# Deformable convolution on one core: the four-corner blend as three two-operand operations, and the offset convolution with its weights held still

## Chip, core and metric

One core of one Trainium2 chip runs the whole program. The metric is the device time in microseconds (us) of one execution, lower is better; the median of the runs shown counts.

## What is computed

The input is x (2 images, 128 channels, 64 x 64 pixels). A layer normalisation over channels is followed by four deformable-convolution branches with 49, 1, 1 and 9 taps (60 taps in all), a pooled branch, a 1 x 1 fusion, and then a spectral mixer over the 4096 pixels as tokens. The part that matters here, cut from the reference:

```python
offset = conv2d(x, off_w, off_b, pad)
mask = 2.0 * sigmoid(conv2d(x, mod_w, mod_b, pad))
py = base_y + off[:, :, 0]
px = base_x + off[:, :, 1]
# bilinear sample of x at (py, px): four gathered corners, four weights
sampled = v00*(1-wy)*(1-wx) + v01*(1-wy)*wx + v10*wy*(1-wx) + v11*wy*wx
y = einsum('bckhw,ock->bohw', sampled * mask, reg_w)
```

For each pixel and tap the offset convolution gives three numbers (row, column, mask): 180 output columns in all. They become one row number into a table and four corner weights.

## The kernel before, in words

The function `stage_branches` does this part. The pixels of both images are cut into 16 groups (`NG`) of 512; a group is four tiles of 128 pixels, pixels on the partitions. A **step** is one tap of one group; there are 16 x 60 = 960 steps, and a step does this:

- GpSimd (POOL, line 441) issues four gathers, one for each tile: 128 table rows of 2 KB (all four corners, 512 numbers) into the buffer `G`, which has six slots (`RING`). The first gather of a step waits until the slot was blended six steps ago (`blended`).
- ScalarE (ACT, line 476) multiplies corner 0 by its weight in place (four operations).
- VectorE (DVE) multiplies corners 1 to 3 by theirs (line 582, 1536 numbers a partition) and then adds the four corners with a reduction whose innermost stride is 512 bytes (line 588, 2048 numbers in, 512 out), into one of three buffers `acc`.
- TensorE (PE) turns the four tiles (line 678), ACT copies them out of PSUM (line 484), and two steps later (`LAG`) PE contracts them with the tap's weights (line 690).

Beside the steps runs the work that makes the offsets of the next groups. `convolve` (line 666) holds the padded pixels of one tile still and lets up to 3 x 60 weight columns move: 49 products for a tile, spread over ten of every eleven steps. Its pixels come from `win`, seven copies shifted by a column each, loaded by SP in pieces of 256 bytes (line 341). At the twelfth step DVE waits for the tile's result (`om_done`) and turns it into row numbers and weights (`rows`, lines 544 to 559, and `weights`, 566 to 573); SP writes them to memory (line 345) and loads them again when their group starts (line 350). The first four tiles are convolved ahead of the first step. Each engine's program is written out by hand, step by step, so its order is fixed; engines meet through semaphores only.

Of the kernel before, what the change touches and what calls it, by code (L numbers as in the profile page):

```python
# [11 lines left out]
PAD = 3  # L12
# [5 lines left out]
RR = 10  # L18
# [200 lines left out]
def stage_branches(nc, x, xn, tables, wom, base_om, bias_om, row_off, regw, ident, eps6, om_dram, y_dram, ystats, xpart):  # L219

    ctx = ExitStack()
    with ctx:
# [6 lines left out]
        win = sb("win", [C, 7, RR + 1, W])  # L229
# [27 lines left out]
        ps_o = [ctx.enter_context(nc.psum_tensor(f"ps_o{h}", [128, 3, 128], F32)) for h in range(2)]  # L257
# [4 lines left out]
        rows_loaded = pair("rows_loaded")  # L262
# [10 lines left out]
        r_loaded = sem("r_loaded")  # L273
        gathered = [sem(f"gathered{s}") for s in range(RING)]
        first_corner = sem("first_corner")
        weighted = sem("weighted")
        blended = sem("blended")
# [24 lines left out]
        TILE_STEPS = 11  # L302
# [3 lines left out]
        block = ctx.enter_context(nc.Block())  # L306
# [3 lines left out]
        PAIRS = HP // 2  # L310
# [6 lines left out]
        def tile_at(n, late):  # L317
            m, i = divmod(n - late, TILE_STEPS)
            return m + AHEAD if i == 0 and 0 <= m < NTILE - AHEAD else None
# [5 lines left out]
        def rows_count(p):  # L325
            return sum(16 * (2 + (q % 5 == 0)) for q in range(p % 2, p + 1, 2))

        def om_tile(m):
            return om[0][:, m, :, :] if m < AHEAD else om_next[:, :, :]

        @block.sync
        def _(sp):
# [3 lines left out]
            def load_rows(p):  # L336
                b, q = divmod(p, PAIRS)
                s = 2 * (p % 5)
                for row, slot in ((0, s), (1, s + 1)) if s else ((0, s), (1, s + 1), (0, RR)):
                    src = bass.AP(tensor=xn[b].tensor, offset=(2 * q + row) * HP, ap=[[HP * HP, C], [1, 7], [1, W]])  # L340
                    sp.dma_start(win[:, :, slot, :], src).then_inc(rows_loaded[p % 2], 16)
# [6 lines left out]
            def load_om(g):  # L348
                sp.wait_ge(spilled, 16 * (4 * g + 4 - AHEAD))
                sp.wait_ge(blended, (g - 1) * TAPS + RING)  # L350
                sp.dma_start(om[g % 2][:].rearrange("p j a t -> p (j a t)"),
                             om_dram[g].rearrange("p j a t -> p (j a t)")).then_inc(om_loaded[g % 2], 16)
# [40 lines left out]
            om_at = {max((g - 1) * TAPS + 4, 4 * TILE_STEPS * g + 6): g for g in range(1, NG)}  # L393
            for t in range(1, AHEAD):
                sp.wait_ge(om_done, t)
                load_rows(t + 4)
            for n in range(NT + 5):
                g, k = divmod(n, TAPS)
                m = tile_at(n, 0) if n else AHEAD
                if m is not None:  # L400
                    sp.wait_ge(om_done, m)
                    b, t = divmod(m - 1, NTILE // 2)
                    for q in range(t, t + 1 if t < NTILE // 2 - 1 else PAIRS):
                        p = PAIRS * b + q + 5
                        if p < 2 * PAIRS:
                            if p == PAIRS:
                                sp.wait_ge(xn_stored, 16 * (2 + GI))
                            load_rows(p)
                m = tile_at(n, TILE_STEPS + 4)
# [26 lines left out]
        def _(pool):  # L436
# [12 lines left out]
            for n in range(RING, NT):  # L449
                g, k = divmod(n, TAPS)  # L450
                if k == 0:
                    pool.wait_ge(om_loaded[g % 2], 16 * ((g + 1) // 2))
                    if g == GI:
                        pool.wait_ge(table_written, 16 * 8 * GI)
# [5 lines left out]
        def _(act):  # L460
# [48 lines left out]
            for n in range(NT + LAG + 1):  # L509
# [9 lines left out]
                m = tile_at(n, TILE_STEPS + 2)  # L519
                if m is not None:  # L520
                    sigmoid(m)
                c = chunk_at(n, 2)
# [7 lines left out]
        def _(dve):  # L530
# [10 lines left out]
            def rows(m):  # L541
                st = Steps(dve, step, m * PER)
                dve.wait_ge(om_done, m + 1)
                st.then(nc.vector.tensor_tensor(P[:], ps_o[m % 2][:, :, 0:TAPS], base[:], ALU.add))  # L544
# [14 lines left out]
                st.then(nc.vector.tensor_copy(om_tile(m)[:, 0, :].bitcast(I32), row))  # L559
                assert st.n == ROW_STEPS  # L560

            def weights(m):
                st = Steps(dve, step, m * PER + ROW_STEPS)
                w = om_tile(m)
# [4 lines left out]
                for r in range(2):  # L569
                    last = nc.vector.tensor_tensor(w[:, 2 + 2 * r, :], a[:, r, :], fr[:, 1, :], ALU.mult)  # L570
                st.then(last)
                for r in range(2):
                    last = nc.vector.tensor_tensor(w[:, 1 + 2 * r, :], a[:, r, :], w[:, 2 + 2 * r, :], ALU.subtract)
# [4 lines left out]
            def blend(n):  # L578
                g, k = divmod(n, TAPS)
                corners = G[k % RING][:, :, :].rearrange("p j (c d) -> p j c d", c=4)  # L580
# [43 lines left out]
            for n in range(NT + 5):  # L624
# [3 lines left out]
                m = tile_at(n, TILE_STEPS + 1)  # L628
# [1132 lines left out]
```

## Time and profile before

| | |
|---|---|
| median of 3 runs | 7729.18 us (7715.97 to 7730.77) |
| the profiled execution, its own time | 7724.29 us |
| its span, first to last instruction | 7722.6 us |
| DVE busy | 6317.4 us (82%) |
| PE matmul busy | 5029.5 us (65%) |
| POOL busy | 4526.0 us (59%) |
| ACT busy | 2564.9 us (33%) |
| granted TensorE clock, mean | 0.862 of full speed |

Busy time counts instructions that execute; an engine that waits is idle. A group's row gives the line, the operation, its output and inputs, the count, the busy time and the mean of one; behind the bar stands the engine's idle time just ahead of it and what ended most of that.

### The profile page before, as it was taken

What the parts mean: (1) busy time and instruction counts of PE and PEld (TensorE: products, weight loads), DVE (VectorE), ACT (ScalarE), POOL (GpSimd) and SP (SyncE); (2) the same over time, 40 slices, a digit from 0 to 9 for tenths busy, and PEclk for the clock granted to TensorE, in tenths of its full rate; (3) what the DMA queues carried; (4) which work ended last, traced back from release to release, by engine and by line L of the source; (5) the groups of instructions that cost most, each with busy time, mean ns of one, the idle gap of its engine ahead of it and who ended that gap; (6) DMA issues with size and microseconds to landing.
All of it is one profiled execution on the core that took longest, in us unless ns stands there. A gap on an engine that the chain in (4) does not pass through costs nothing. (4 is left out here: it accounts for less than half of the span.)

```text
span 7722.6 us, 67577 instructions
## 1 busy us (share of the span) xinstructions
PE 5029.5 (65%) x19428; PEld 3225.0 (42%) x19428; DVE 6317.4 (82%) x4744; ACT 2564.9 (33%) x6392; POOL 4526.0 (59%) x4363
## 2 busy tenths in 40 slices
PE   3656666665665666665666555555555565899998
PEld 3434444443343434443444322222222222677777
DVE  2989989988898889888989899999999944566665
ACT  0323323232222222222223232332333243366664
POOL 1767667766676667666767677777777710122221
PEclk9888888888998889888988887778777777899999
DMA  6666666666666656665656566666666655555555
GB/s 200 183 186 192 186 186 190 193 178 169 177 193 170 178 170 183 172 176 163 200 162 192 168 182 189 187 192 182 187 183 194 185 193 193 179 152 148 146 152 175
DMA packets 705057, 1387.29 MB, mean 180 GB/s; under 512 B 227608, under 2 KB 385688, under 8 KB 703136
## 3 DMA queue, kind: packets, MB, share of 16 engines
q0 software_dynamic: 327680, 1044.66, 47.8%
q1 hardware_dynamic: 348784, 320.40, 13.6%
q10 hardware_dynamic: 28336, 19.10, 0.8%
q8 instruction: 126, 2.06, 0.1%
q14 instruction: 131, 1.07, 0.0%
HBM read 1268.08 MB, written 115.72 MB: 179 GB/s over the span
## 5 line engine op out<-in xcount | busy, mean ns | idle before, releaser
L441 POOL DMA_INDIRECT G<-table,om x3840 | 4255.6, 1108 | 1874.4 <-issue 1120.4
L588 DVE TENSOR_REDUCE acc<-G 128x512 f32<-128x2048 f32 x960 | 3517.2, 3664 | 247.7 <-issue 52.2
L690 PE MATMUL ps_y<-sT,R 128*128 128x512 f32 x3840 | 2276.5, 725 | 85.8 <-ACT sT L484 63.9
L678 PE MATMUL ps_t<-ident,acc 128*128 128x128 f32 x3840 | 755.2, 329 | 2302.0 <-DVE acc L588 1736.7
L484 ACT ACTIVATE sT<-ps_t 128x512 f32<-128x512 f32 x960 | 572.7, 597 | 3836.8 <-PE ps_y L690 2265.8
L582 DVE TENSOR_TENSOR G<-G,om 128x1536 f32<-128x1536 f32 x960 | 1678.5, 1748 | 13.8 <-DMA G<-table,om 3.7
L678 PEld LDWEIGHTS ps_t<-ident,acc 128*128 128x128 f32 x3840 | 490.6, 163 | 2805.6 <-DVE acc L588 2124.7
L476 ACT ACTIVATE G<-G,om 128x128 f32<-128x128 f32 x3840 | 1215.9, 391 | 7.7 <-DMA G<-table,om 7.6
L690 PEld LDWEIGHTS ps_y<-sT,R 128*128 128x128 f32 x3840 | 821.8, 237 | 733.2 <-issue 663.0
L666 PEld LDWEIGHTS ps_o<-wom,win 128*128 128x128 f32 x6272 | 956.0, 201 | 401.6 <-issue 395.7
L666 PE MATMUL ps_o<-wom,win 128*128 128x147 f32 (+1 forms) x6272 | 970.3, 303 | 68.1 <-issue 35.9
L1479 DVE TENSOR_TENSOR vl<-ps_v,vh 128x512 fp32r<-128x512 f32 x1024 | 657.2, 686 | 335.0 <-ACT vh L1428 335.0
L1413 POOL DMA_DIRECT2D ut<-spec_dram x512 | 263.4, 514 | 894.6 <-PE ps_v L1494 637.7
L1428 ACT ACTIVATE vh<-ps_v 128x512 fp32r<-128x512 f32 x1024 | 580.3, 596 | 299.6 <-PE ps_v L1494 273.1
L1517 PE MATMUL ps_yf<-vh,mh 128*128 128x512 f32 x1024 | 413.8, 404 | 0.0
L1517 PE MATMUL ps_yf<-vh,ml 128*128 128x512 f32 x1024 | 411.5, 402 | 0.0
L1517 PE MATMUL ps_yf<-vl,mh 128*128 128x512 f32 x1024 | 409.5, 400 | 0.0
L1494 PE MATMUL ps_v<-tt,ut 96*128 96x512 f32 x1024 | 367.9, 401 | 16.1 <-DMA tt<-kern_dram 9.8
L544 DVE TENSOR_TENSOR P<-ps_o,base 128x180 f32<-128x180 f32 x64 | 21.8, 341 | 365.7 <-remote 288.9
L1494 PEld LDWEIGHTS ps_v<-tt,ut 96*128 96x128 f32 x1024 | 194.9, 191 | 71.6 <-DMA ut<-spec_dram 19.6
L1517 PEld LDWEIGHTS ps_yf<-vh,mh 128*128 128x128 f32 x1024 | 194.1, 190 | 47.9
L1517 PEld LDWEIGHTS ps_yf<-vh,ml 128*128 128x128 f32 x1024 | 193.0, 188 | 50.2
(169 smaller groups left out, 1610.5 us busy)
## 6 DMA issues: line engine op xcount, KB each, us to landing
tt<-kern_dram SPq DMA_DIRECT2D x512, 192.0 KB, 3.4
G<-table,om POOLq DMA_INDIRECT x3840
win<-xn SPq DMA_DIRECT2D x154, 224.0 KB
y_dram<-yb SPq DMA_DIRECT2D x64, 512.0 KB
yin<-y_dram SPq DMA_DIRECT2D x16, 2048.0 KB, 8.4
ut<-spec_dram POOLq DMA_DIRECT2D x256, 96.0 KB, 3.4
spec_dram<-spec_hi SPq DMA_DIRECT2D x64, 256.0 KB, 2.6
ut<-spec_dram POOLq DMA_DIRECT2D x256, 48.0 KB, 3.0
```

The source lines that it names most:

```text
L441: pool.indirect_dma_start(G[k % RING][:, j, :], None, tables[g // GI], bass.IndirectOffsetOnAxis(ap=om[g % 2][:, j, 0, k:k + 1].bitcast(I3 ...
L476: last = nc.scalar.activation(G[k % RING][:, j, 0:C], G[k % RING][:, j, 0:C], ACT.Copy, scale=om[g % 2][:, j, 1, k:k + 1])
L484: nc.scalar.activation(sT[n % 2][:, :], ps_t[n % 2][:, :], ACT.Copy).then_inc(copied, 1)
L582: nc.vector.tensor_tensor(corners[:, :, 1:4, :], corners[:, :, 1:4, :], om[g % 2][:, :, 2:5, k:k + 1].to_broadcast([128, 4, 3, C]), ALU.mult)\
L588: nc.vector.tensor_reduce(acc[n % 3][:, :, :], corners.rearrange("p j c d -> p j d c"), AX.X, ALU.add)\
L666: last = nc.tensor.matmul(ps_o[m % 2][:, :, 0:columns(tap)], win[:, kx, s:s + 2, :].rearrange("c y x -> c (y x)"), wom[:, tap, :, 0:column ...
L678: last = nc.tensor.transpose(ps_t[n % 2][:, 128 * j:128 * j + 128], acc[n % 3][:, j, :], ident[:, :])
L690: last = nc.tensor.matmul(ps_y[:, half, :], R[:, k, 128 * half:128 * half + 128], sT[n % 2][:, :], start=(k == t0), stop=(k == ends[br] - 1))
L1428: nc.scalar.activation(vh[c][:, n, :, :], spread(ps_v[n % BANKS]), ACT.Copy).then_inc(v_high, 1)
L1479: nc.vector.tensor_tensor(vl[c][:, n, :, :], spread(ps_v[n % BANKS]), vh[c][:, n, :, :].bitcast(F32), ALU.subtract).then_inc(v_low, 1)
L1494: nc.tensor.matmul(ps_v[n % BANKS][:, :], ut[j][:, SRC[c][p], :], tt[j][:, :, :].rearrange("p r n -> p (r n)"), start=True, stop=True).the ...
L1517: last = nc.tensor.matmul(ps_y[q][:, :], m[:, c, k, :], v[c][:, :, k, :], start=(c == 0 and k == 0 and n == 0), stop=(c == 1 and k == KF - ...
```

## The change

In words:

- **Blend.** Multiplying corners 1 to 3, adding corners 2 and 3 onto 0 and 1 (1024 numbers), and adding the two halves (512 numbers) are now three SCALAR_TENSOR_TENSOR operations, each with two SBUF tensors as inputs and a constant 1.0. The reduction is gone. The weights lie in a tensor of their own, `omw`, so that an operand has two dimensions, and are loaded by a second transfer.
- **Offset convolution.** From group 1 on the weights are held still (128 columns, then 52) and 512 pixels move, out of one padded block per group (`xr`, 14 rows of 70): 98 products a group, spread over 52 steps (36 for group 1). ACT copies the result out (`copy_conv`), and eight transposes a group (`turn_conv`) bring pixels onto the partitions again. DVE's `rows` and `weights` of a group's four tiles then come within eight steps.
- **Start.** The first four tiles still use the old product, from 14 shifted rows that lie in the space of R's last 25 taps; those taps are loaded after the four tiles are convolved.

Core of the diff:

```diff
-        win = sb("win", [C, 7, RR + 1, W])
+        xr = [sb(f"xr{h}", [C, HR, HP]) for h in range(2)]
+        cT = sb("cT", [128, CH])
+        cT2 = sb("cT2", [REST, CH])
...
-        om = [sb(f"om{h}", [128, 4, 5, TAPS]) for h in range(2)]
+        om = [sb(f"om{h}", [128, 4, 2, TAPS]) for h in range(2)]
+        omw = [sb(f"omw{h}", [128, 4 * 3, TAPS]) for h in range(2)]
...
+        first_win = flat(R[:, WIN_TAP:TAPS, :])[:, 0:7 * HR * W].rearrange("c (k r x) -> c k r x", k=7, r=HR)
...
-        ps_o = [ctx.enter_context(nc.psum_tensor(f"ps_o{h}", [128, 3, 128], F32)) for h in range(2)]
+        ps_c = ctx.enter_context(nc.psum_tensor("ps_c", [128, CH], F32))
+        ps_c2 = ctx.enter_context(nc.psum_tensor("ps_c2", [REST, CH], F32))
+        ps_o = ctx.enter_context(nc.psum_tensor("ps_o", [128, 3 * TAPS], F32))
...
+        SPAN = [0, 36] + [52] * (NG - 2)
+        BEGIN = [0, 1] + [44 + 56 * i for i in range(NG - 2)]
...
-            for p in range(5):
-                load_rows(p)
-            sp.dma_start(R[:], regw).then_inc(r_loaded, 16)
+            for r in range(HR):
+                load_win(r)
+            sp.dma_start(R[:, 0:WIN_TAP, :], regw[:, 0:WIN_TAP, :]).then_inc(r_loaded[0], 16)
+            for gr in (1, 2):
+                load_xr(gr)
...
-            for t in range(1, AHEAD):
-                sp.wait_ge(om_done, t)
-                load_rows(t + 4)
+            sp.wait_ge(om_done, AHEAD)
+            sp.dma_start(R[:, WIN_TAP:TAPS, :], regw[:, WIN_TAP:TAPS, :]).then_inc(r_loaded[1], 16)
...
+            def copy_conv(gr):
+                act.wait_ge(convolved, gr)
+                if gr > 1:
+                    act.wait_ge(om_done, 4 * gr)
+                nc.scalar.activation(cT[:, :], ps_c[:, :], ACT.Copy)
+                nc.scalar.activation(cT2[:, :], ps_c2[:, :], ACT.Copy).then_inc(cT_copied, 1)
...
                 dve.wait_ge(gathered[k % RING], (n // RING) * 64 + 64)
-                nc.vector.tensor_tensor(corners[:, :, 1:4, :], corners[:, :, 1:4, :],
-                                        om[g % 2][:, :, 2:5, k:k + 1].to_broadcast([128, 4, 3, C]), ALU.mult)\
-                    .then_inc(weighted, 1)
-                dve.wait_ge(turned, n + 1)
+                nc.vector.scalar_tensor_tensor(part(1, 4), part(1, 4), 1.0,
+                                               omw[g % 2][:, :, k:k + 1].to_broadcast([128, 12, C])
+                                               .rearrange("p (j c) d -> p j c d", j=4),
+                                               ALU.mult, ALU.mult).then_inc(weighted, 1)
                 dve.wait_ge(first_corner, n + 1)
                 dve.wait_ge(weighted, n + 1)
-                nc.vector.tensor_reduce(acc[n % 3][:, :, :], corners.rearrange("p j c d -> p j d c"), AX.X, ALU.add)\
+                nc.vector.scalar_tensor_tensor(part(0, 2), part(2, 4), 1.0, part(0, 2), ALU.mult, ALU.add)\
+                    .then_inc(paired, 1)
+                dve.wait_ge(turned, n + 1)
+                dve.wait_ge(paired, n + 1)
+                nc.vector.scalar_tensor_tensor(acc[n % 3][:, :, :], whole(1), 1.0, whole(0), ALU.mult, ALU.add)\
                     .then_inc(blended, 1)
...
+            def convolve(gr, lo, hi):
...
+                for tap in range(lo, hi):
+                    ky, kx = divmod(tap, 7)
+                    rows = xr[gr % 2][:, ky:ky + 8, kx:kx + W]
+                    cols = wom[:, tap, :, :].rearrange("c a t -> c (a t)")
+                    nc.tensor.matmul(ps_c[:, :], cols[:, 0:128], rows, start=(tap == 0), stop=(tap == 48))
+                    last = nc.tensor.matmul(ps_c2[:, :], cols[:, 128:128 + REST], rows, start=(tap == 0), stop=(tap == 48))
...
+            def turn_conv(m):
+                gr, j = divmod(m, 4)
+                pe.wait_ge(cT_copied, gr)
+                pe.wait_ge(om_read, m + 1)
+                nc.tensor.transpose(ps_o[:, 0:128], cT[:, 128 * j:128 * j + 128], ident[:, :])
+                nc.tensor.transpose(ps_o[:, 128:128 + REST], cT2[:, 128 * j:128 * j + 128],
+                                    ident[0:REST, 0:REST]).then_inc(om_done, 1)
...
```

The order of instructions at three places. DVE in the steps of group 0 and later, around the weights of a tile, before (`a`, `sg`, `fr` and `om_next` belong to the offsets, `G` and `acc` to the step):

```order
L582 TENSOR_TENSOR G<-G,om 128x4x384
L588 TENSOR_REDUCE acc<-G 128x512
L566 SCALAR_TENSOR_TENSOR a<-sg,fr 128x60
L567 SCALAR_TENSOR_TENSOR a<-sg,a 128x60
L570 TENSOR_TENSOR om_next<-a,fr 128x60 x2
L573 TENSOR_TENSOR om_next<-a,om_next 128x60 x2
```

and now:

```order
L623 SCALAR_TENSOR_TENSOR G<-G,omw 128x4x384
L629 SCALAR_TENSOR_TENSOR G<-G 128x4x256
L633 SCALAR_TENSOR_TENSOR acc<-G 128x512
L606 SCALAR_TENSOR_TENSOR a<-sg,fr 128x60
L607 SCALAR_TENSOR_TENSOR a<-sg,a 128x60
L610 TENSOR_TENSOR om_next<-a,fr 128x60 x2
L613 TENSOR_TENSOR om_next<-a,om_next 128x60 x2
```

The step's second operation became two; the offsets' own operations are the same.

PE in two steps of a tile's convolution, before (`ps_t` the turned step, `ps_y` its contraction, `ps_o` the offsets):

```order
L666 MATMUL ps_o<-wom,win 128x3x49 x3
L666 MATMUL ps_o<-wom,win 128x3x60 x2
L678 MATMUL ps_t<-ident,acc 128x128 x4
L690 MATMUL ps_y<-sT,R 128x512 x2
L666 MATMUL ps_o<-wom,win 128x3x60
L666 MATMUL ps_o<-wom,win 128x3x49 x4
```

and now, where group 1's result is turned and group 2's convolution begins (`ps_c` stands for both `ps_c` and `ps_c2`):

```order
L733 MATMUL ps_o<-ident,cT 128x128
L734 MATMUL ps_o<-ident,cT 128x52
L742 MATMUL ps_t<-ident,acc 128x128 x4
L754 MATMUL ps_y<-sT,R 128x512 x2
L724 MATMUL ps_c<-xr,wom 128x512
L725 MATMUL ps_c<-xr,wom 52x512
```

About five short products a step became about two long ones.

SP ahead of the first step, before (`table` and the second `xn` are zeroed borders for image 1):

```order
L341 DMA win<-xn 128x7x64 x11
L381 DMA R<-in_regw 128x15360
L385 DMA table<-yb 67x1024 x2
L388 DMA table<-yb 63x1024 x2
L392 DMA xn<-xnp 128x210 x2
L341 DMA win<-xn 128x7x64 x9
```

and now (the shifted rows are the first `R<-xn`):

```order
L367 DMA R<-xn 128x7x64 x14
L418 DMA R<-in_regw 128x8960
L375 DMA xr<-xn 128x980 x2
L424 DMA table<-yb 67x1024 x2
L427 DMA table<-yb 63x1024 x2
L431 DMA xn<-xnp 128x210 x2
L433 DMA R<-in_regw 128x6400
```

All rows of the first four tiles now stand ahead of R, none behind the borders.

## Rows read from the trace of the kernel before

**Rows 1.** Busy time in the steps: window, length, busy us (count) of PE, PEld, DVE, ACT, POOL, clock, DMA share, GB/s

```profile
190.00:6255.00 6065.00, 3674.75 (x13622) 2190.14 (x13623) 5446.93 (x3118) 1779.77 (x5018) 4236.14 (x3820) 0.85 0.64 181
```

**Rows 2.** Costliest groups of the page, and line 588's first and last start

```profile
L441 POOL DMA_INDIRECT G<-table,om x3840 | 4255.6, 1108 | 1874.4 <-issue 1120.4
L588 DVE TENSOR_REDUCE acc<-G 128x512 f32<-128x2048 f32 x960 | 3517.2, 3664 | 247.7 <-issue 52.2
L582 DVE TENSOR_TENSOR G<-G,om 128x1536 f32<-128x1536 f32 x960 | 1678.5, 1748 | 13.8 <-DMA G<-table,om 3.7
...
L588 DVE TENSOR_REDUCE acc<-G x960: 3617/3664/3734, 192.5 to 6243.9; 128x512 f32<-128x2048 f32 x192
```

**Rows 3.** Timeline of one step late in the stage: start, us, instruction, [idle before]

```profile
5294.14 0.95 POOL L441 DMA_INDIRECT G<-table,om  x1 [0.30 <-issue]
5294.21 1.75 DVE L582 TENSOR_TENSOR G<-G,om 128x1536 f32<-128x1536 f32 x1
...
5295.39 1.39 POOL L441 DMA_INDIRECT G<-table,om  x1 [0.30 <-issue]
5296.09 3.66 DVE L588 TENSOR_REDUCE acc<-G 128x512 f32<-128x2048 f32 x1
5297.08 0.95 POOL L441 DMA_INDIRECT G<-table,om  x1 [0.30 <-issue]
```

**Rows 4.** What line 544 (the first operation on a tile's offsets) waited for

```profile
remote: 288.9, 36
PE ps_o L666: 76.9, 4
```

**Rows 5.** Timeline ahead of the first step

```profile
100.50 28.52 PE L666 MATMUL ps_o<-wom,win 128*128 128x180 f32 x196 [32.04 <-DMA win<-xn]
...
153.95 27.42 PE L666 MATMUL ps_o<-wom,win 128*128 128x180 f32 x196 [24.93 <-issue]
...
187.19 0.95 POOL L441 DMA_INDIRECT G<-table,om  x1 [6.54 <-DVEq L576]
...
190.59 1.76 DVE L582 TENSOR_TENSOR G<-G,om 128x1536 f32<-128x1536 f32 x1 [3.73 <-DMA G<-table,om]
```

**Rows 6.** Timeline: three gathers that meet a small DVE operation

```profile
272.84 0.28 DVE L555 TENSOR_TENSOR fr<-P,fl 128x120 f32<-128x120 f32 x1
272.91 1.03 POOL L441 DMA_INDIRECT G<-table,om  x1 [0.30 <-issue]
...
982.18 0.27 DVE L556 SCALAR_TENSOR_TENSOR a<-fl 128x60 f32<-128x60 f32 x1
982.20 0.95 POOL L441 DMA_INDIRECT G<-table,om  x1 [0.30 <-issue]
...
1066.45 0.22 DVE L567 SCALAR_TENSOR_TENSOR a<-sg,a 128x60 f32<-128x60 f32 x1
...
1066.56 0.95 POOL L441 DMA_INDIRECT G<-table,om  x1 [0.75 <-DVE acc L588]
```

**Rows 7.** Groups by line: the longest three-operand operation of the program, in the spectral stage

```profile
L1322 DVE SCALAR_TENSOR_TENSOR mw<-mr,wi,mw 128x1024 f32<-128x1024 f32 x12 | 15.4, 1285 | 0.4
```

**Rows 8.** Timeline of PE: one turn, and one contraction at either clock

```profile
2009.27 0.66 PE L678 MATMUL ps_t<-ident,acc 128*128 128x128 f32 x4 [3.35 <-DVE acc L588]
...
2009.76 1.88 PE L690 MATMUL ps_y<-sT,R 128*128 128x512 f32 x4
...
1843.43 3.62 PE L690 MATMUL ps_y<-sT,R 128*128 128x512 f32 x4
```

**Rows 9.** DMA queue of the gathers from 5000 to 6000 us: packets, MB, share of 16 engines

```profile
q0 software_dynamic: 54856, 179.78, 63.4%
```

**Rows 10.** Three windows in the columns of rows 1: steps with convolution, without, and after the steps

```profile
1600.00:2600.00 1000.00, 612.45 (x2554) 395.79 (x2555) 874.90 (x553) 279.35 (x794) 671.85 (x605) 0.87 0.63 178
...
5000.00:6000.00 1000.00, 568.28 (x1371) 256.64 (x1369) 925.24 (x368) 311.47 (x879) 742.85 (x686) 0.78 0.66 188
...
6800.00:7300.00 500.00, 500.00 (x2148) 399.49 (x2147) 335.48 (x523) 312.14 (x555) 131.66 (x256) 1.00 0.55 149
```

More of the change, by code:

```diff
@@ L17 @@
 GI = HW // CH
-RR = 10
+HR = CH // W + 2 * PAD
+REST = 3 * TAPS - 128
+WIN_TAP = 35
 NG = B * GI
@@ L305, in stage_branches @@
         X_FIRST, X_STEP = 14, 28
-        block = ctx.enter_context(nc.Block())
+        work = ExitStack()
+        block = work.enter_context(nc.Block())
         ends = [t0 + n for t0, n in BRANCHES]
@@ L315, in columns, with share_at, group_at, tile_at @@
             return TAPS if 2 <= ky <= 4 and 2 <= kx <= 4 else 49
-        def tile_at(n, late):
-            m, i = divmod(n - late, TILE_STEPS)
-            return m + AHEAD if i == 0 and 0 <= m < NTILE - AHEAD else None
+        SPAN = [0, 36] + [52] * (NG - 2)
+        BEGIN = [0, 1] + [44 + 56 * i for i in range(NG - 2)]
+        def share_at(n):
+            for gr in range(1, NG):
+                i = n - BEGIN[gr]
+                if 0 <= i < SPAN[gr]:
+                    return gr, 49 * i // SPAN[gr], 49 * (i + 1) // SPAN[gr]
+            return None
+        def group_at(n, late):
+            for gr in range(1, NG):
+                if n == BEGIN[gr] + SPAN[gr] + late:
+                    return gr
+            return None
+        def tile_at(n, late, step):
+            for gr in range(1, NG):
+                j, i = divmod(n - BEGIN[gr] - SPAN[gr] - late, step)
+                if i == 0 and 0 <= j < 4:
+                    return 4 * gr + j
+            return None
         def chunk_at(n, late):
@@ L323, in chunk_at, with plane @@
             return c if i == 0 and 0 <= c < GI else None
[L325 to L329, printed above, removed]
+        def plane(m, c):
+            if m >= AHEAD:
+                return om_next[:, c, :]
+            return om[0][:, m, c, :] if c < 2 else omw[0][:, 3 * m + c - 2, :]
         @block.sync
@@ L334, in _, with load_win, load_xr @@
                 sp.sem_inc(stored[h], 16)
[L336 to L341, printed above, removed]
+            def load_win(r):
+                src = bass.AP(tensor=xn[0].tensor, offset=r * HP, ap=[[HP * HP, C], [1, 7], [1, W]])
+                sp.dma_start(first_win[:, :, r, :], src).then_inc(win_loaded[r // 8], 16)
+            def load_xr(gr):
+                b, i = divmod(gr, GI)
+                if gr >= 3:
+                    sp.wait_ge(convolved, gr - 2)
+                if gr == GI:
+                    sp.wait_ge(xn_stored, 16 * (2 + GI))
+                sp.dma_start(flat(xr[gr % 2][:]), xn[b][:, 8 * i:8 * i + HR, :].rearrange("c y x -> c (y x)"))\
+                    .then_inc(xr_loaded[gr % 2], 16)
             def spill(m):
@@ L558, in rows @@
                     dve.wait_ge(spilled, 16 * (m - AHEAD))
-                st.then(nc.vector.tensor_copy(om_tile(m)[:, 0, :].bitcast(I32), row))
+                st.then(nc.vector.tensor_copy(plane(m, 0).bitcast(I32), row))
                 assert st.n == ROW_STEPS
@@ L664, in convolve @@
                     ky, kx = divmod(tap, 7)
[L665 to L667 removed]
+                    last = nc.tensor.matmul(out[:, :, 0:columns(tap)],
+                                            first_win[:, kx, 2 * m + ky:2 * m + ky + 2, :].rearrange("c y x -> c (y x)"),
                                             wom[:, tap, :, 0:columns(tap)], start=(tap == centre),
@@ L719, in _ @@
                     contract(n - LAG)
-                m, i = divmod(n, TILE_STEPS)
-                if m < NTILE - AHEAD and i:
-                    convolve(m + AHEAD, share(i - 1), share(i))
+                part = share_at(n)
+                if part is not None and part[1] < part[2]:
+                    convolve(*part)
+                m = tile_at(n, 3, 2)
+                if m is not None:
+                    turn_conv(m)
+                if n == WIN_TAP - 2:
+                    pe.wait_ge(r_loaded[1], 16)
                 c = chunk_at(n, 0)
@@ L730, in _ @@
                 contract(n)
+        work.close()
+        with nc.Block() as clearing:
+            @clearing.sync
+            def _(sp):
+                for s in [xn_turned, xn_copied, xn_summed, xn_stored, table_written, ln_step]:
+                    sp.sem_clear(s)
 def group_affine(dve, act_sem, st, sq, var, sd, a, b, gm, gamma, beta, ready, nc):
```

86 lines of the change are left out of this document (43 added, 43 removed).

## Prediction, made before the changed kernel ran

> **What bounds the kernel now.** I read the busy time by stage first, then the costliest groups, then one step as a timeline. In the stage of the steps DVE is busy 5446.93 of 6065 us, POOL 4236.14, PE 3674.75, ACT 1779.77 [rows 1]. Two DVE lines make nearly all of it: the reduction, 960 x 3.664 us, and the multiplication, 960 x 1.748 [rows 2]. The first step begins at 190.59 [rows 5] and the last reduction at 6243.9 [rows 2]; it ends 3.66 later, so the stage takes 6057 us, 6.31 a step. Of that 1.75 + 3.66 + 0.13 (the gap between the two) [rows 3] = 5.54 is the blend. The other 0.77 x 960 = 739 us is the small work on offsets (busy 5446.93 - 3517.2 - 1678.5 = 251.2) and waiting: 365.8 us at the first operation on a tile's offsets [rows 4] and part of the 247.7 ahead of the reduction [rows 2].
>
> POOL is next. In the step shown a free gather lasts 0.95 us and 0.30 passes before the next: 1.255, so four take **5.02 us**. But one gather there lasts 1.39: it starts at 5295.39, inside the multiplication (5294.21 to 5295.96), and ends 0.82 after the multiplication's end. The gather that starts inside the reduction, at 5297.08, lasts 0.95 [rows 3]. So a TENSOR_TENSOR with two SBUF inputs holds a gather, a reduction doesn't. The mean over all gathers, 1.108 [rows 2], is a mixture of both kinds.
>
> **The change, part by part.**
>
> *Blend on DVE.* Removed: 3.664 a step. Kept: the multiplication, 1536 numbers, under another name, 1.75. Added: an operation of 1024 numbers and one of 512. The nearest row is a three-operand operation of 1024 numbers in the spectral stage, 1.285 [rows 7]. From 1536 to 1024 numbers 0.463 us are saved, so 512 cost about 1.285 - 0.463 = 0.82. With three gaps of 0.13: 1.75 + 1.285 + 0.82 + 0.39 = 4.25 us, and with the small work (251.2 / 960 = 0.26) 4.51. That is below POOL's 5.02. DVE no longer sets the step if the gathers run freely.
>
> *Gathers.* Unchanged in number and bytes: 960 x 5.02 = **4819 us**, if the new operations don't hold them. This is the term that decides, and no row shows a gather that starts well inside a long SCALAR_TENSOR_TENSOR. The bounds are: never held (5.02), and held as by line 582 (rival A, 6.44). The nearest rows: with a small TENSOR_TENSOR at 272.84 the gather that starts 0.07 after it lasts 1.03; with a SCALAR_TENSOR_TENSOR at 1066.45 the gather that starts 0.11 after it lasts 0.95 [rows 6], as an undisturbed one, though only 0.11 of that operation was left and a hold could hide there. Against it: the SCALAR_TENSOR_TENSOR at 982.18, 0.02 ahead of a gather, took 0.27, against 0.22 in the other row [rows 6], so the two do meet. I take "not held", by the only row in which such an operation ran when a gather asked; the evidence is thin, and the chance below says so.
>
> The Trainium skill (SBUF — State Buffer, Who interferes with whom) states that a DVE instruction with two SBUF inputs contends with a GpSimd instruction that reads SBUF, whatever the operation's name; that speaks against this change. The trace agrees for TENSOR_TENSOR [rows 3]; by the rule all three new operations would hold gathers, and the time would be rival A's 7830 instead of 6630.
>
> *Small operations that still hold gathers.* The TENSOR_TENSOR among the offsets' operations remain ((0.08 for one) [rows 6]). Bounds: 0, and all small work, 251 us, as if POOL stood still in it. I take **100**, somewhat under the middle, since only part of them have two SBUF inputs.
>
> *Offset convolution on PE.* Removed: 49 products a tile. Added: 98 products of 512 moving pixels a group over 52 steps, 1.88 a step. A contraction is two products of 512 moving columns and takes 1.88 at the upper clock (2.4 GHz) and 3.62 at the lower (1.2) [rows 8], so one product is 0.94 or 1.81. A step of PE is then 0.66 (turn) + 1.88 + 1.77 = 4.31 at the upper clock, below 5.02; at the lower, 0.66 + 3.62 + 3.41 = 7.7, above. At the granted clock of the middle windows, 0.87, 4.31 becomes 4.95; at the 0.78 of the steps without convolution 5.53 [rows 10]. After the steps, where PE was busy all 500 us, it was granted 1.00 [rows 10]. PE, busy four fifths of a step, should see more of the upper level than now (612 of 1000 us at 0.87). Bounds: 0 and rival B's 390; I take **60**, near the lower end. Group 1's 36 steps need 2.72 products each, 0.66 + 1.88 + 2.56 = 5.1: 3 us, inside the 60.
>
> *Waits for offsets.* The waits at line 544, 288.9 us in 36 of them, 8.0 each, and 76.9 more [rows 4], lie now on DVE, the bound. Afterwards DVE has slack and the wait covers only its own queue: the blends behind it, then PE's turn and POOL, which waits only for a slot blended six steps before. Six slots are 30 us; less landing (2.45 from a gather's end to the first step [rows 5]) and blend (4.25) some 23 us are left, so a wait of 8 us reaches no gather. The four tiles of a group now come within eight steps: the small work of four tiles, 251.2 / 60 = 4.2 us each, makes 17 us in 40, DVE falls behind by 8 x 4.25 + 17 - 40 = 11 us. That also fits the 23. Cost nothing; without the slots it would be 11 us a group, 160 in all. The reduction is also no longer waiting for PE's turn ahead of 3.66 us of work: only the last, 512-number operation does.
>
> *ACT, SP, DMA.* ACT is busy 1779.77 / 960 = 1.85 a step; two copies a group change nothing. SP's wait for a free block stands at the start of a step and queues its spills behind it, whose data are wanted many steps later: nothing. The gathers took 63.4% of the 16 DMA engines at 686 in 1000 us [rows 9]; at 5.02 a step they are 797, so 74%. Under that landing may lengthen, which six slots hide.
>
> *Start.* The convolution of the first four tiles runs from 100.50, in two stretches of 28.52 and 27.42 us with a gap of 24.93 between them, the second stretch after rows that come late [rows 5]. Now all 14 rows stand ahead of R in SP's queue: **-25 us**. Bounds: -30 and 0, if more rows ahead make the first wait longer. The rest of R has 33 steps to come. A block that clears semaphores: +5, estimated, with the engines meeting once more.
>
> **The sum.** 4819 + 100 + 60 = 4979 for the stage against 6057: -1078; -25 + 5 more: -1098. 7724.29 - 1098 = 6626 for an execution such as the profiled one; the median stands 4.9 above it, so **6630 us**. Without both allowances and with the larger gain at the start it is 6470; with 251 and 100 for them 6820. That is the likeliest case's own range.
>
> **The rivals.**
>
> *A, slower: the new operations hold gathers as line 582 does.* Place: POOL. Count from the end of a step's fourth gather. The next step's gathers start at 0.30, 1.56 and 2.81. The data land and the multiplication starts at 2.45 [rows 5], ends at 4.20; the third gather is held and ends 0.82 later, 5.02. The 1024-number operation runs from 4.33 to 5.62, the fourth gather asks at 5.32, is held, and ends at 6.44. The step is **6.44**, 6182 for 960. Point of decision: landing later than 2.81, since then the third gather runs before the lock and the fourth is held by the multiplication alone: 2.9 + 1.75 + 0.82 = 5.5. If one step in ten lands late: 6182 - 90 + 100 (small work) = 6192, against 6057: +135; with the start and the clearing, 7724 + 115 = about **7830** (7930 with none, 7730 with about two in ten). For: line 582 [rows 3], and the stretch at 982.18. Against: the row at 1066.56.
>
> *B: PE becomes the bound.* At the clock of 0.78 [rows 10] a step with convolution takes 5.53: 764 such steps (36 + 14 x 52) and 196 of 5.02 are 5209, 390 above POOL's 4819; with 100 and the start, about **6960**. Against: 1.00 where PE was always busy.
>
> *C: the change doesn't make the sums cheaper.* If the additions go at the reduction's 3664 / 2048 = 1.79 ns a number, they take 1.83 + 0.92, the blend 1.75 + 2.75 + 0.39 = 4.89, with small work 5.15, and DVE is the bound again: 4944, and the 365.8 us of waits [rows 4] come back: 5310, about **6960** too. Against: the 1.285 of [rows 7].
>
> **Chances.** The forecast 0.54, A 0.32, B 0.08, C 0.06. A holds both signs: slower 0.26, no change 0.02, faster 0.04 where many landings are late. So faster 0.54 + 0.08 + 0.06 + 0.04 = 0.72, same 0.02, slower 0.26; the bound is 0.2%, 15 us, about what a measurement of this kernel can tell from no change. The range goes from 6470 to 7860: it takes in the likeliest case, B and C, and A up to a little over its price; what is left out is A with all landings early (about 0.12) and the forecast's tails (0.05).
>
> **What would show it.** Right: the gathers' mean falls from 1.108 to about 0.97 and POOL is busy or issuing without pause, DVE waits for gathered data ahead of its multiplication, the multiplication stays at 1.75, the additions take 1.2 to 1.3 and 0.7 to 0.8, no waits of PE on the way, a step of 5.1 to 5.2, the first step at about 165. Wrong by A: gathers that end 0.82 after a DVE operation, mean 1.3 or more. Wrong by B: POOL waits for `blended` while PE is always busy, at a clock below 0.87. Wrong by C: additions of 1.8 and 0.9. A first step later than 190 would make the term of the start wrong.

## The result, and the profile after

The changed kernel takes 7704.71 us (median of 13 runs, 7697.16 to 7712.43), the kernel before 7719.41 (13 runs): ratio **0.9983**, 95% interval 0.9976 to 0.9991. That is 15 us, practically no change. The forecast was 6630. The profiled execution took 7701.75 us, its span is 7700.1.

The groups of the page, and behind them line 623's own answer (min/median/max ns, first and last start):

```profile
L472 POOL DMA_INDIRECT G<-table,om x3840 | 4912.7, 1279 | 1222.1 <-issue 947.4
L623 DVE SCALAR_TENSOR_TENSOR G<-G,omw 128x1536 f32<-128x1536 f32 x960 | 1687.9, 1758 | 1924.9 <-DMA G<-table,om 1898.0
L629 DVE SCALAR_TENSOR_TENSOR G<-G 128x1024 f32<-128x1024 f32 x960 | 1176.3, 1225 | 104.6 <-DVE G L623 4.1
L633 DVE SCALAR_TENSOR_TENSOR acc<-G 128x512 f32<-128x512 f32 x960 | 664.4, 692 | 103.9 <-DVE G L629 4.6
...
L623 DVE SCALAR_TENSOR_TENSOR G<-G,omw x960: 1724/1758/1833, 166.7 to 6225.3; 128x1536 f32<-128x1536 f32 x192
```

The same window as [rows 1]:

```profile
190.00:6255.00 6065.00, 4301.71 (x10772) 1707.33 (x10770) 3828.73 (x4098) 1789.12 (x5014) 4873.70 (x3806) 0.87 0.62 177
```

DVE fell from 5447 to 3829 us and now waits 1898 us for gathered data. POOL rose from 4236 to 4874, with the same gathers: their mean went from 1.108 [rows 2] to 1.279, not to 0.97. The step is still (6225.3 - 166.7) / 959 = 6.32 us. One step, beside [rows 3]:

```profile
3001.11 0.95 POOL L472 DMA_INDIRECT G<-table,om  x1 [0.30 <-issue]
3002.07 1.76 DVE L623 SCALAR_TENSOR_TENSOR G<-G,omw 128x1536 f32<-128x1536 f32 x1 [2.53 <-DMA G<-table,om]
3002.37 2.28 POOL L472 DMA_INDIRECT G<-table,om  x1 [0.30 <-issue]
3003.93 1.23 DVE L629 SCALAR_TENSOR_TENSOR G<-G 128x1024 f32<-128x1024 f32 x1
3004.95 1.03 POOL L472 DMA_INDIRECT G<-table,om  x1 [0.30 <-issue]
3005.26 0.69 DVE L633 SCALAR_TENSOR_TENSOR acc<-G 128x512 f32<-128x512 f32 x1
3006.28 0.95 POOL L472 DMA_INDIRECT G<-table,om  x1 [0.30 <-DVE acc L633]
```

A gather is called *held* here when it lasts longer than the 0.95 us of an undisturbed one because a DVE operation is running. The third gather starts at 3002.37 inside line 623 (to 3003.83) and ends at 3004.65, 0.82 after it; the fourth starts inside line 629 (to 3005.16) and ends at 3005.98, again 0.82 after. In this step the cycle is rival A's, place for place. Over all records the four gathers of a step last 1.03, 0.99, 1.99 and 1.11 in the mean, and the median step is 6.43 (rival A: 6.44). 183 of 959 steps, from one start of line 623 to the next, are under 6 us. 97 of them have small work on a tile's offsets in the same step or the one before, so that DVE comes late and a gather can get in ahead of it; the others are not explained by that.

What answers to [rows 4] and [rows 5], the waits of DVE for offsets and the start:

```profile
L585 DVE TENSOR_TENSOR P<-ps_o,base x64: 337/345/346, 114.4 to 5433.6; 128x180 f32<-128x180 f32 x64
...
  PE ps_o L709: 48.6, 4
  PE ps_o L734: 43.6, 34
...
98.52 15.72 PE L709 MATMUL ps_o<-wom,R 128*128 128x180 f32 x98 [29.68 <-DMA R<-xn]
114.91 12.98 PE L709 MATMUL ps_o<-wom,R 128*128 128x180 f32 x98 [0.66 <-DVEq L586]
```

The waits fell from 365.8 to 94, and the gap of 24.93 us at the start is gone.

### The profile page after: what moved, and what is told of

The parts are those of the page before. It is cut to its first block and busy times, and to the rows that moved or that the text cites. A ratio compares the mean times of both kernels' runs of the same rounds, so it can differ in the third digit from the quotient of the medians.

```text
span 7700.1 us, 63816 instructions
## 1 busy us (share of the span) xinstructions
PE 5662.3 (74%) x16608; PEld 2740.6 (36%) x16608; DVE 4714.2 (61%) x5704; ACT 2581.2 (34%) x6416; POOL 5182.4 (67%) x4363
## 5 line engine op out<-in xcount | busy, mean ns | idle before, releaser
L472 POOL DMA_INDIRECT G<-table,om x3840 | 4912.7, 1279 | 1222.1 <-issue 947.4
L623 DVE SCALAR_TENSOR_TENSOR G<-G,omw 128x1536 f32<-128x1536 f32 x960 | 1687.9, 1758 | 1924.9 <-DMA G<-table,om 1898.0
L754 PE MATMUL ps_y<-sT,R 128*128 128x512 f32 x3840 | 2312.3, 735 | 91.1 <-ACT sT L515 86.0
L742 PE MATMUL ps_t<-ident,acc 128*128 128x128 f32 x3840 | 724.9, 319 | 1675.7 <-DVE acc L633 1655.3
L629 DVE SCALAR_TENSOR_TENSOR G<-G 128x1024 f32<-128x1024 f32 x960 | 1176.3, 1225 | 104.6 <-DVE G L623 4.1
L724 PE MATMUL ps_c<-xr,wom 128*128 128x512 f32 x1470 | 805.9, 631 | 0.0
L725 PE MATMUL ps_c<-xr,wom 128*52 128x512 f32 x1470 | 787.4, 616 | 0.0
L633 DVE SCALAR_TENSOR_TENSOR acc<-G 128x512 f32<-128x512 f32 x960 | 664.4, 692 | 103.9 <-DVE G L629 4.6
L724 PEld LDWEIGHTS ps_c<-xr,wom 128*128 128x128 f32 x1470 | 311.0, 215 | 414.4 <-issue 414.4
L725 PEld LDWEIGHTS ps_c<-xr,wom 128*52 128x52 f32 x1470 | 125.9, 125 | 595.8 <-issue 595.8
```

The source lines that it names most:

```text
L472: pool.indirect_dma_start(G[k % RING][:, j, :], None, tables[g // GI], bass.IndirectOffsetOnAxis(ap=om[g % 2][:, j, 0, k:k + 1].bitcast(I3 ...
L623: nc.vector.scalar_tensor_tensor(part(1, 4), part(1, 4), 1.0, omw[g % 2][:, :, k:k + 1].to_broadcast([128, 12, C]) .rearrange("p (j c) d - ...
L629: nc.vector.scalar_tensor_tensor(part(0, 2), part(2, 4), 1.0, part(0, 2), ALU.mult, ALU.add)\
L633: nc.vector.scalar_tensor_tensor(acc[n % 3][:, :, :], whole(1), 1.0, whole(0), ALU.mult, ALU.add)\
L724: nc.tensor.matmul(ps_c[:, :], cols[:, 0:128], rows, start=(tap == 0), stop=(tap == 48))
L725: last = nc.tensor.matmul(ps_c2[:, :], cols[:, 128:128 + REST], rows, start=(tap == 0), stop=(tap == 48))
```

## The experiments

Ratios are to the kernel before on the same chip, with their 95% intervals. "A" is the multiplication, "B" the addition of 1024 numbers, "C" that of 512. Each diff shows the core of an edit. "Steps took" gives the mean step.

**Does the operation's name matter?** A, B and C as TENSOR_TENSOR:

```diff
-nc.vector.scalar_tensor_tensor(part(0, 2), part(2, 4), 1.0, part(0, 2), ALU.mult, ALU.add)
+nc.vector.tensor_tensor(part(0, 2), part(0, 2), part(2, 4), ALU.add)
```

> The three operations of the blend as TENSOR_TENSOR instead of SCALAR_TENSOR_TENSOR, same sizes and order. Theory H (any DVE operation with two SBUF inputs holds a gather that starts inside it, whatever its name, and the gather ends 0.82 us after it): the same step, 6.3 us, time 7680 to 7730 us, third gather of a step near 2.0 us in the mean, fourth near 1.1. Rival N (the name of the operation matters, the three-operand form holds less or more): the gathers' mean differs from 1.279 by over 0.05 us and the time moves by over 60 us.

0.9936 (0.9914 to 0.9959), 7698.76 us; as expected:

```profile
L472 POOL DMA_INDIRECT G<-table,om x3840 | 4913.7, 1280 | 1221.5 <-issue 949.4
L623 DVE TENSOR_TENSOR G<-G,omw 128x1536 f32<-128x1536 f32 x960 | 1687.6, 1758 | 1923.1 <-DMA G<-table,om 1903.4
```

The gathers' mean is 1.280 against 1.279, A takes 1.758 in both. The name makes no difference.

**Each half of the change alone.** The new convolution with the old blend, and the old convolution with the new blend (as TENSOR_TENSOR); of the first:

```diff
-nc.vector.scalar_tensor_tensor(part(0, 2), part(2, 4), ...)
+nc.vector.tensor_reduce(acc[n % 3][:, :, :], part(0, 4).rearrange("p j c d -> p j d c"), AX.X, ALU.add)
```

> The new offset convolution and start, with the old blend (TENSOR_TENSOR, then the reduction). Theory H: the reduction holds no gather, so a step is DVE's 1.75 + 3.66 + 0.13 + 0.26 of small work = 5.8 to 5.95 us and POOL is not the bound; the waits for offsets are gone with the new convolution: 7200 to 7360 us, faster than both kernels. Rival P (the step of 6.3 us is set by PE, whose new convolution is the same here, or by the landing of the data, not by held gathers): 7650 us or more.

0.9931 (0.9903 to 0.9958), 7699.11 us: missed. The gathers' mean is 1.112 and the median step 5.48, but one step in ten takes over 8.8 us, with 515 us of waiting ahead of the reduction (247.7 before):

```profile
L629 DVE TENSOR_REDUCE acc<-G 128x512 f32<-128x2048 f32 x960 | 3520.6, 3667 | 515.3 <-issue 194.3
```

The waits for offsets fell by 295 us (365.7 to 70.8), those at the reduction rose by 268: what was won at one place was lost at the other.

> The kernel before with its old convolution and start, and only the blend in three two-input operations. Theory H: the step is the cycle of landing, multiplication, addition and held gather as in the changed kernel, 6.3 us; the waits for offsets fall into DVE's slack: 7700 to 7760 us. Rival P (the new convolution keeps the changed kernel at 6.3 us a step): 7000 us or less. If the waits for offsets are not hidden: 8000 us.

0.9978 (0.9967 to 0.9988), 7702.92 us, as expected: gathers' mean 1.272, DVE waiting 1914.7 us for data. The blend alone gives the changed kernel's stage, and the new convolution is not what holds it.

**Useless work ahead of A.** If held gathers set the step, a later A should make it shorter:

```diff
+nc.vector.bn_stats(idle[:, :], flat(R[:, 0:2, :])[:, 0:256])
 nc.vector.scalar_tensor_tensor(part(1, 4), part(1, 4), 1.0, ...)
```

> The changed kernel with one useless operation more on DVE: a BN_STATS of 256 numbers (one input, about 0.41 us) after the wait for a step's data and ahead of its first multiplication. Theory H: the multiplication then starts at about 2.5 + 0.45 = 2.95 us after the fourth gather's end, behind the start of the third gather of the next step (2.81), which is no longer held; the fourth is held by the multiplication only: a step of 5.5 to 5.8 us, 6950 to 7200 us, faster by 7 to 10% for more work. Rival L (the step is the chain from landing through the blend, held gathers are only a symptom): 0.4 us a step longer, about 8080 us. Rival P (PE sets the step): no change.

> The version with the useless operation, now 512 numbers instead of 256 (about 0.68 us). With 256 the multiplication began 2.75 to 2.95 us after the fourth gather's end, on either side of the next step's third gather (2.81), and steps alternated between 5.4 and 6.8 us. Theory H: with 0.68 it begins at 3.0 to 3.3, always behind that gather's start: a third gather of about 0.95 us in nearly all steps, a fourth of 1.5 to 1.8, steps of 5.7 to 6.0 us without alternation, 7150 to 7400 us, faster than with 256 for still more useless work. Rival L (the useless operation only adds): 0.25 us a step more than with 256, about 7750 us.

With 256 numbers 0.9695 (0.9658 to 0.9731), 7509.18 us; with 512 **0.9341** (0.9300 to 0.9382), **7191.18 us**, a complete kernel, faster than the kernel before and the changed one. Steps took 6.11 and 5.78. The first size was too small: A fell on either side of the third gather's start and steps alternated. With 512:

```profile
3010.30 0.69 DVE L624 BATCH_NORM_STATS2 idle<-R 128x6 f32<-128x512 f32 x1 [1.08 <-DMA G<-table,om]
3010.81 0.94 POOL L473 DMA_INDIRECT G<-table,om  x1 [0.30 <-issue]
3010.91 1.74 DVE L625 SCALAR_TENSOR_TENSOR G<-G,omw 128x1536 f32<-128x1536 f32 x1
3012.05 1.42 POOL L473 DMA_INDIRECT G<-table,om  x1 [0.30 <-issue]
3012.76 1.23 DVE L631 SCALAR_TENSOR_TENSOR G<-G 128x1024 f32<-128x1024 f32 x1
```

A starts 0.10 behind a gather, which is not held; the next waits 0.5 instead of 1.3 us.

**A in two halves**

```diff
+for h in range(2):
+    half = G[k % RING][:, 2 * h:2 * h + 2, C:4 * C]...
+    nc.vector.scalar_tensor_tensor(half, half, 1.0, ...)
```

> The changed kernel with the multiplication of 1536 numbers as two of 768 (about 0.95 us each), nothing else. Theory H: the gather that is held gets its turn between the two halves, after 0.95 instead of 1.75 us at most, and the longest hold is that of the 1024-number operation: a step of 5.4 to 5.8 us, 6850 to 7200 us. Rival L: the blend is one operation longer, 0.1 to 0.2 us a step, 7800 to 7900 us. Rival G (a gather is not let in between two operations that follow each other without a pause): no change, within 60 us.

0.9913 (0.9890 to 0.9936), 7676.23 us: the expected time was missed, but the gather was let in between the halves.

```profile
3002.87 1.83 DVE L625 SCALAR_TENSOR_TENSOR G<-G,omw 128x768 f32<-128x768 f32 x2 [2.34 <-DMA G<-table,om]
3003.37 1.27 POOL L472 DMA_INDIRECT G<-table,om  x1 [0.30 <-issue]
3004.80 1.23 DVE L631 SCALAR_TENSOR_TENSOR G<-G 128x1024 f32<-128x1024 f32 x1
3004.94 1.90 POOL L472 DMA_INDIRECT G<-table,om  x1 [0.30 <-issue]
```

The third gather ends 0.82 after the first half (3003.82), but the fourth then meets the whole of B instead of its end (1.90 against 1.03). What one gather won, the next lost.

**Many short operations**: twelve of 128 numbers that multiply and add at once, with either convolution; then with corner 0 on DVE as well and six buffers `acc`:

```diff
+last = nc.vector.scalar_tensor_tensor(dst, whole(c)[:, j, :], omw[g % 2][:, 3 * j + c - 1, k:k + 1],
+                                      whole(0)[:, j, :], ALU.mult, ALU.add)
```

> The changed kernel with its blend as twelve SCALAR_TENSOR_TENSOR operations of 128 numbers a step, each of which multiplies one tile's corner by that tile's weight (a scalar per partition) and adds it to the sum; the operations with a broadcast weight tensor are gone. By the rows of this operation at 60, 512, 1024 and 1536 numbers (0.222, 0.692, 1.225, 1.758 us: 0.16 + 1.04 ns a number) each takes 0.29, a step 3.5 us. Theory H (a gather waits for the end of the operation in which it starts, and is let in between two operations): no hold is longer than 0.29 us, a step is POOL's 5.02 plus 0.1 to 0.3: 6550 to 6800 us, gathers' mean 0.97 to 1.02. Rival G (no gather is let in between operations that follow without a pause): a hold of up to 3.5 us, a step of 6 us or more, 7400 us or more. Rival P (PE sets the step): 7650 us or more.

> The kernel before with its old convolution and start, and the blend in twelve operations of 128 numbers. Theory H: POOL is the bound as with the new convolution and has slots for the late offsets: 6580 to 6850 us, within 60 us of the twelve-operation version with the new convolution. If the old convolution's waits for offsets are not hidden by six slots: 200 to 350 us longer than that version.

> The twelve-operation version with corner 0 multiplied on VectorE too (four TENSOR_SCALAR of 128 numbers a step), so that ScalarE has no part in the blend, and with six buffers for the blended step instead of three. In the twelve-operation version the steps had a median of 5.04 us, POOL's floor, but one in ten took over 13 us, with waits for ScalarE's corner 0 behind late results of PE. Theory H with S (holds are short, and what was left came through ScalarE): a step of 5.1 to 5.8 us, 6600 to 7250 us. Rival B (PE with its late results can't keep up with 5 us a step at all): 7500 us or more, with waits of DVE for free buffers. Rival G (the many short operations starve the gathers): gathers' mean above 1.3 us, POOL never waiting for a slot.

1.0330 (1.0275 to 1.0385), 8000.1 us; 1.0523 (1.0456 to 1.0590), 8123.28; 1.0243 (1.0199 to 1.0287), 7902.35. All missed. In the first the median step is 5.04, about POOL's 5.02, but one in ten takes over 13 us while DVE waits 1383 us for ScalarE's corner 0. In the third that wait is gone and the gathers starve, mean 1.298:

```profile
3000.40 2.18 DVE L630 SCALAR_TENSOR_TENSOR G<-G,omw 128x128 f32<-128x128 f32 x8
3001.22 3.24 POOL L472 DMA_INDIRECT G<-table,om  x1 [0.30 <-issue]
3002.50 1.13 DVE L630 SCALAR_TENSOR_TENSOR acc<-G,omw 128x128 f32<-128x128 f32 x4
```

These operations last 0.34 and start every 0.26; the gather waits for the last of them (3003.63) plus 0.82.

**What if no gather were held?** A and B replaced by reductions, with one input and about the same lengths, with either convolution. The products and the first sums are left out, so these versions tell of time only:

```diff
+nc.vector.tensor_reduce(sums[:, 0:12], part(1, 4), AX.X, ALU.add)
+nc.vector.tensor_reduce(sums[:, 12:20], part(2, 4), AX.X, ALU.add)
```

> The changed kernel with the multiplication and the addition of 1024 numbers replaced by reductions that read the same 1536 and 1024 numbers and write 12 and 8: operations with one input and about the same length (a reduction of 512 numbers takes 0.68 us here, as the addition of 512). The products and the first sums of the blend are left out, so that its time is that of the changed kernel if no gather were held. Theory H: gathers' mean 0.95 to 0.98, a step of 5.0 to 5.3 us, 6500 to 6800 us: the time that the prediction forecast, so that its other terms were right and the held gathers alone made the difference. Rival B (without held gathers PE and its late results take over): DVE waits ahead of its last operation for a free buffer, a step of 5.5 us or more, 6950 us or more.

> The same two reductions in the kernel before, with its old convolution and start; the products and the first sums of the blend are left out here too. Theory H: POOL is the bound, and six slots hide the late offsets: 25 us later start, within 80 us of the version with the new convolution. If the old convolution's late offsets reach POOL: 150 us or more behind that version, which then is what the new convolution would be worth.

0.9961 (0.9939 to 0.9984), 7725.29 us, and 1.0052 (1.0035 to 1.0069), 7794.32. The first missed by over 900 us: there is a second limit. The second stayed 69 us behind the first, inside the 80 that were expected. Of the first, groups, and a stretch of its timeline:

```profile
L473 POOL DMA_INDIRECT G<-table,om x3840 | 3642.5, 949 | 2504.9 <-DVE acc L630 1276.3 <-issue 1179.0 <-DVEq L617 49.6
L627 DVE TENSOR_REDUCE sums<-G 128x8 f32<-128x1024 f32 x960 | 1171.0, 1220 | 1963.5 <-ACT G L508 1290.7 <-issue 596.0 <-DVE sums L624 4.7
...
5837.84 0.60 ACT L516 ACTIVATE sT<-ps_t 128x512 f32<-128x512 f32 x1 [17.87 <-remote]
...
5838.58 1.08 PE L739 MATMUL ps_t<-ident,acc 128*128 128x128 f32 x4 [13.39 <-issue]
...
5839.63 1.22 DVE L627 TENSOR_REDUCE sums<-G 128x8 f32<-128x1024 f32 x1 [11.42 <-ACT G L508]
```

Hardly any gather is held (0.949; what is over that sums to 13 us, C's and the small operations' holds included), and POOL waits for slots. DVE waits for corner 0, which stands in ScalarE's program behind the copy of a turned step; the copy at 5837.84 waits for PE, whose last recorded operation ended at 5838.58 - 13.39 = 5825.19: the copy starts 12.6 us after it. I call that a *late result* and set each of the 960 copies against the latest recorded end of a turn, a contraction or ScalarE's own last operation. The delays of more than 1 us sum to 1545 us here, 606 in the kernel before, 740 with the new convolution alone, 1410 with twelve operations, and **2** in the changed kernel. 215 of the 235 late copies here start within 0.2 us of an update, in the trace, of one of the two semaphores that PE raises behind its turns and contractions; so it is PE's signal that comes late, and not ScalarE that is slow. Ends on PE are modelled in a profile, so the trace doesn't tell whether PE itself worked later than recorded.

**Where do the late results come from?** Six buffers `acc`, and ScalarE two steps further ahead with corner 0, in the convolution-only version; then, in the version without holds, gathers of half the bytes (half of the sampled data is left out), contractions of 8 columns instead of 512 (nearly all of the contraction is left out), a slower DVE, and four slots:

```diff
-acc = [sb(f"acc{h}", [128, 4, C]) for h in range(3)]
+acc = [sb(f"acc{h}", [128, 4, C]) for h in range(6)]
...
-tables[g // GI],
+tables[g // GI].rearrange("r (h d) -> (r h) d", h=2),
...
+cols = CH if k == t0 else 8
...
+nc.vector.bn_stats(idle[:, :], flat(R[:, 0:2, :])[:, 0:512])
...
-RING = 6
+RING = 4
```

> The version with the new convolution and the old blend, with six buffers for the blended step instead of three, and ScalarE two steps further ahead with corner 0. Theory S (there DVE is the bound at 5.48 us a step plus 0.27 of small work, and the other 0.56 us are signals of PE that come 5 to 10 us late every 60 to 120 us and reach DVE through the few buffers): most of its 515 us of waiting at the reduction goes, 7200 to 7400 us. Rival M (the waits come from DVE's or the memory's side): no change, 7650 us or more.

> The version without held gathers, with gathers of half the bytes (1 KB a row instead of 2, out of a table seen as rows of half the length; corners 2 and 3 are zeros, so the values differ and half of the sampled data is left out). Theory T (the gathers' traffic makes PE's results late): late results nearly gone, a step of 5.0 to 5.4 us, 6500 to 6850 us. Theory W (PE's own work does): no change, 7600 us or more.

> The version without held gathers, with the contraction of every tap but the first of a branch cut from 512 moving columns to 8 (nearly all of the contraction is left out). PE's work a step falls from 4.3 to about 2.9 us at the upper clock. Theory W (PE's own work makes its results late): late results fall by half or more, a step below 5.7 us, 7100 us or less, 6550 us if they vanish. Theory T: no change, 7550 us or more.

> The version without held gathers, with the useless operation of 0.68 us ahead of the blend, so that DVE takes at least 4.5 us a step. Theory C (PE's results come late when DVE catches up at under 4 us a step and PE works without a pause): late results fall, the time falls below 7400 us, as with the useless operation in the version with held gathers (7191). Theories T and W: no change or longer, 7700 us or more.

> The version without held gathers with four slots instead of six, so that at most four steps of gathers follow without a pause. Theory Q: fewer or shorter late results, faster than 7650 us. Theory K (late results come for another reason and more slots only hide them): slower, 7800 us or more.

| version | ratio | us | late results, us |
|---|---|---|---|
| convolution only, six buffers (740 with three) | 0.9965 (0.9947 to 0.9982) | 7694 | 1052 |
| without holds (1545), half the bytes | 0.9945 (0.9926 to 0.9964) | 7668 | 1545 |
| without holds, nearly no contraction | 0.9938 (0.9920 to 0.9955) | 7668 | 2171 |
| without holds, slower DVE | 0.9962 (0.9942 to 0.9983) | 7683 | 1421 |
| without holds, four slots | 0.9989 (0.9976 to 1.0001) | 7702 | 1539 |

None of these changes removed them. The number of gathered rows was the same in all five, so whether it plays a part is not tested. PE's amount of work is not the limit either: with nearly no contraction PE is busy 3267 us between 190 and 6255 us instead of 4124, and the time is much the same. Whoever goes on from here should note that these five, the two versions without holds, the convolution-only version and the kernel before all take 6.29 to 6.38 us a step in the mean, although their median step runs from 3.78 to 5.48. So a common limit seems to lie there. It is not simply the rate of the gathers: with the useless 512 numbers steps took 5.78.

**Pauses on POOL**, in the version without holds and in the kernel before:

```diff
 for j in range(4):
+    if j:
+        pool.memset(pause[:], 0.0).then_inc(paused, 1)
+        pool.wait_ge(paused, 3 * (n - RING) + j)
     gather(g, k, j)
```

> The version without held gathers (products and first sums left out), with three small useless operations on POOL between the four gathers of a step, each waited for: about 0.2 to 0.3 us each, POOL's step 5.6 to 5.9 us instead of 5.02. Theory Q (PE's results come late when POOL issues gathers without a pause for many microseconds): late results fall by more than half, a step of 5.7 to 6.0 us, 7050 to 7400 us, faster for a slower POOL. Otherwise: no change or slower, 7700 us or more.

> The kernel before with the same pauses on POOL, nothing left out. Theory Q: fewer late results (lags over 1 us sum to about 600 us there), 7300 to 7600 us. Otherwise: 7700 us or more, since POOL with its held gather and the pauses comes near 6.2 us a step.

**0.9397** (0.9378 to 0.9417), 7255.44 us, and 1.0235 (1.0218 to 1.0252), 7902.52. In the first the late results nearly halve, to 798 us, and the step falls to 5.86; the wait ahead of the second reduction falls from 1963.5 us to 806.5:

```profile
L475 POOL DMA_INDIRECT G<-table,om x3840 | 3765.4, 981 | 1377.0 <-issue 619.4
L632 DVE TENSOR_REDUCE sums<-G 128x8 f32<-128x1024 f32 x960 | 1171.0, 1220 | 806.5 <-issue 379.6
```

In the second none over 1 us is left (606 before) and the reduction waits 131 us instead of 247.7, but POOL, with held gathers (mean 1.231) and pauses, now needs 6.5 us a step. So late results become fewer where gathers are slowed, by pauses or by holds (2 us in the changed kernel). That is an association; by what path gathers would delay PE's signals stays open, and four slots, which should have helped, didn't.

## Why the prediction was wrong, step by step

- **Bound and DVE's prices**: the prices are right. The additions took 1.225 and 0.692 (1.285 and 0.82 assumed), A 1.758, and DVE ceased to be the busiest engine. That DVE alone set the kernel before is doubtful: without holds, a DVE that can do a step in 3.78 us (the median) gained nothing.
- **Gathers, "not held": the step that failed.** The two-input operations hold them, under either name; in the changed kernel 4 x 1.279 + 4 x 0.305 = 6.34 us a step against 5.02. The row that I leaned on could not have shown a hold: that operation ended at 1066.67, a held gather ends 0.82 later, 1067.49, and an undisturbed one ended at 1067.51 anyway [rows 6]. The stretched operation at 982.18 was the row that counted (62 of the 64 operations of line 556 take 0.22; the two that take 0.27 each have a gather about 0.01 behind their start), and I put it second.
- **Rival A** had mechanism, place and step (6.44; median 6.43). Its price, 7830 (its own terms add up to 7724 + 115 = 7839), took one step in ten as short; nearly two in ten were. It named that case: 7730 at two in ten (about 7750 by its terms), against 7705 measured. The stated range covers 7705 only because it takes in this rival.
- **PE, 60 us**: a second step that failed. Even without holds the time stayed at 7725, about 1100 us above the 6630 forecast, with 1545 us of late results, for which the sum has no term. It was not rival B, as less work on PE changed nothing. How much of the 1100 is due to late results is not shown apart; with about half of them the time was 7255. Part of [rows 4] may have been the same thing: the new convolution removed the waits at the offsets, and as much came back at the reduction.
- **Small operations, 100 us**: too much, where it could be seen: without holds by A and B, what all gathers together last over 0.949 each is 13 us.
- **Waits for offsets**, hidden: right in the changed kernel (94 us, all on an engine with slack). **Start**: -25 forecast, 190.59 to 166.7 measured, -24.

So the change did what it says on DVE, 1618 us less work, but the gathers now lose 1275 us to holds (over 0.949 each; 614 before), which makes POOL the bound at the step that the kernel before already had, 6.32 us against 6.31. Nothing here shows that the two had to agree.

## What to carry to other kernels

Before shortening the bound engine, work out whether its new operations stop the next one, and read that from operations that lie well inside the overlap, not from one whose remainder is shorter than what could be hidden. Where two engines exclude each other, phase counts for more than length: 0.69 us of useless work at the right place saved over 6%, and halving the longest hold saved almost nothing. Two limits can lie at the same height; take one away alone, as with the reductions here, before pricing what it hides.

## What the runs showed of the hardware

- A gather that starts inside a two-input DVE operation ends 0.82 us after that operation's end, for TENSOR_TENSOR and SCALAR_TENSOR_TENSOR alike: of 971 that started inside line 623, 958 did (5th to 95th percentile 0.815 to 0.822). The other 13 started at most 0.043 us behind the operation's start and lasted 0.95; there the operation took 1.79 to 1.83 instead of 1.76. Reductions (2521 gathers started inside line 588 of the kernel before) and BN_STATS held none. The Trainium skill (SBUF — State Buffer, Who interferes with whom) states that a DVE instruction with two SBUF inputs contends with a GpSimd instruction that reads SBUF. The traces agree, for both names.
- The hold isn't always given up between two operations: with operations of 0.34 us that start every 0.26 a gather lasted 3.24 us, through nine of them. Between two of 0.955 it was let in.
- PE's signals can reach ScalarE 1 to 17 us after PE's recorded ends (235 times in the version without holds, 6 us in the median); 1545 us of it there, 798 with pauses on POOL, 2 in the changed kernel. Its cause was not settled.
